# How a kernel's wait generator compares two tiles: flat intervals or partition and column ranges

**Profile.** How to read it: one execution, slowest core, us unless ns; L and a number is a source line. 1 busy time by engine, 2 the same in 40 slices (tenths; PEclk the granted TensorE clock), 3 DMA queues, 4 the chain that set the end, 5 groups by cost and what they waited for, 6 DMA issues and landing times.

```text
span 9659.5 us, 67345 instructions; the slowest of 8 cores (9630.8 to 9659.5 us)
## 1 busy us (share of the span) xinstructions
PE 5701.2 (59%) x19624; PEld 2124.0 (22%) x19624; DVE 907.3 (9%) x1188; ACT 1245.6 (13%) x2001; POOL 364.2 (4%) x653
## 2 busy tenths in 40 slices
PE   3463445454446666666666666666666666666665
PEld 2220101010012222222222222222222222222222
DVE  2363312111010000000000000000000000000000
ACT  1111121212211011010101101010110101011010
POOL 0001010000000000000000000000000000000000
PEclk9985555555558888888888888788888888888887
DMA  1000000000012222222222222222222222222222
GB/s 40 13 20 9 18 0 18 0 18 0 0 36 60 38 41 42 37 44 37 42 42 37 42 40 44 37 40 42 37 42 38 46 40 40 40 40 44 35 46 63
DMA packets 68441, 325.41 MB, mean 34 GB/s; under 512 B 7656, under 2 KB 7912, under 8 KB 50928
## 3 DMA queue, kind: packets, MB, share of 16 engines
q0 software_dynamic: 56032, 276.87, 16.5%
q1 hardware_dynamic: 12048, 44.25, 1.3%
HBM read 581.16 MB, written 16.78 MB: 62 GB/s over the span
## 4 chain that ended last, share of the span: by engine, by line
PE 57%; DMA 23%; DVE 7%; issue 5%; ACT 5%; POOL 2%; DVEq 0%; ACTq 0%; POOLq 0%; SPq 0%
PE ps L639 24%; PE ps L616 21%; DMA w2g<-w 13%; DMA w1g<-w 9%; PE ps L537 4%; ACT expS L530 4%; PE ps L523 4%; DVE msb L438 2%; POOL expS L533 2%; PE ps L549 1%; DVE msb L546 1%; DVE mcb L546 1%; PE ps L319 1%; PE ps L323 1%; PE ps L478 1%
## 5 line engine op out<-in xcount | busy, mean ns | idle before, releaser
L639 PE MATMUL ps<-w2g,hT 128*128 128x512 bf16 x8192 | 2312.7, 452 | 1440.8 <-DMA w2g<-w 1416.9
L616 PE MATMUL ps<-xnT,w1g 128*128 128x512 bf16 x8192 | 1995.4, 409 | 999.4 <-DMA w1g<-w 999.4
L639 PEld LDWEIGHTS ps<-w2g,hT 128*128 128x128 bf16 x8192 | 903.2, 112 | 2850.3 <-issue 2232.3
L623 ACT ACTIVATE hT<-ps,b1s 128x512 bf16<-128x512 f32 x1024 | 705.9, 689 | 5843.2 <-PE ps L616 5843.2
L616 PEld LDWEIGHTS ps<-xnT,w1g 128*128 128x128 bf16 x8192 | 841.8, 104 | 2150.5 <-issue 1330.2
L537 PE MATMUL ps<-expS,vsb 128*65 128x512 bf16 x640 | 388.3, 607 | 728.7 <-POOL expS L533 405.8
L659 DVE SCALAR_TENSOR_TENSOR outacc<-ps,maskc,outacc 128x512 f32<-128x512 f32 x256 | 192.1, 750 | 6563.6 <-PE ps L639 5724.3
L530 ACT ACTIVATE expS<-ps 128x512 bf16<-128x512 f32 x640 | 382.7, 598 | 1331.8 <-PE ps L523 1331.8
L523 PE MATMUL ps<-qTc,kT 64*128 64x512 bf16 x640 | 386.5, 604 | 41.0 <-DVE qTc L445 41.0
L537 PEld LDWEIGHTS ps<-expS,vsb 128*65 128x65 bf16 x640 | 83.3, 130 | 1034.0 <-issue 1034.0
L634 POOL DMA_DIRECT2D w2g<-w x256 | 135.2, 528 | 3782.1 <-PE ps L639 3704.0
(11 more groups left out here) (102 smaller groups left out, 1077.8 us busy)
## 6 DMA issues: line engine op xcount, KB each, us to landing
w1g<-w POOLq DMA_DIRECT2D x128, 1024.0 KB, 7.9
w2g<-w POOLq DMA_DIRECT2D x256, 512.0 KB, 5.2
xin<-x SPq DMA_DIRECT2D x16, 512.0 KB, 3.7
xres<-x SPq DMA_DIRECT2D x16, 512.0 KB, 4.6
out<-ocb SPq DMA_DIRECT2D x16, 512.0 KB, 3.2
outacc<-out SPq DMA_DIRECT2D x1, 8192.0 KB, 35.1
out<-outacc SPq DMA_DIRECT2D x1, 8192.0 KB, 22.0
wb<-wk POOLq DMA_DIRECT2D x1, 2048.0 KB, 17.9
```

The costliest lines, as they stand in the source:

```text
L616: em.op("tensor", (lambda wg_, fl_, k_, tok0_, pp_: lambda te: te.matmul(pp_, wg_[:, (k_ * 4 + fl_) * 128:(k_ * 4 + fl_ + 1) * 128], xnT[: ...
L623: em.op("scalar", (lambda pp_, f_, e_, ch_: lambda s: s.activation(hT[:, f_ * 1024 + ch_ * 512:f_ * 1024 + (ch_ + 1) * 512], pp_, AF.Relu, ...
L639: em.op("tensor", (lambda wg_, fl_, f_, tt_, e_: lambda te: te.matmul(P[tt_][:, 0:512], hT[:, f_ * 1024 + tt_ * 128:f_ * 1024 + (tt_ + 1) ...
```

**Old kernel.**

| | before |
|---|---|
| median of 2 runs | 9858.03 us (9778.03 to 9938.04) |
| profiled execution, its own time | 9661.06 us |
| its span, slowest core | 9659.5 us |
| span of the 8 cores | 9630.8 to 9659.5 us |
| mean granted TensorE clock of the cores | 0.765 to 0.768 |
| TensorE matmul busy | 5701.2 us (59%) |
| ScalarE, VectorE, GpSimd busy | 1245.6, 907.3, 364.2 us |
| expert stage, 2900 to 9660 us: TensorE busy | 4305.31 us of 6760.00 |

**Reference program.**

```python
xn = _layernorm(x, axis=-1)
# attention
q, k, v = (split_heads(xn @ W + b) for W, b in ((Wq, bq), (Wk, bk), (Wv, bv)))
q, k = apply_rope(q, cos, sin), apply_rope(k, cos, sin)
att = softmax(where(causal, q @ k.T / sqrt(64), -1e10))
attn = merge_heads(att @ v) @ Wp + bp
# experts
expert_idx = mod(floor(xn @ wr + br).astype(int32), 8)
for e in range(8):
    h = relu(xn @ W1[e] + b1[e])        # 2048 x 4096
    y = h @ W2[e] + b2[e]               # 2048 x 1024
    out = where(expert_idx == e, y, out)
x = x + attn + out
```

**Patch.** The helper that turns a tile's slice into a region returned one flat interval from first to last element. It now returns a range of partitions and a range of columns for two-dimensional tiles, and two regions conflict only where both ranges meet. Nothing else is changed: the same operations in the same order on each engine. The waits are computed from these regions.

```diff
     span = sum(abs(s) * (c - 1) for s, c in dims)
-    lo, hi = off, off + span
     if len(shape) == 2 and shape[0] <= 128:
         pitch = shape[1]
-        return (t.name, lo // pitch, hi // pitch, lo, hi)
-    return (t.name, 0, 127, lo, hi)
+        if dims and dims[0][0] == pitch:
+            p0 = off // pitch
+            cspan = sum(abs(s) * (c - 1) for s, c in dims[1:])
+            c0 = off % pitch
+            return (t.name, p0, p0 + dims[0][1] - 1, c0, c0 + cspan)
+        p0, p1 = off // pitch, (off + span) // pitch
+        if p0 == p1:
+            return (t.name, p0, p0, off % pitch, off % pitch + span)
+        return (t.name, 0, 127, 0, pitch - 1)
+    return (t.name, 0, 127, off, off + span)
 
 def _overlap(a, b):
-    return a[0] == b[0] and a[3] <= b[4] and b[3] <= a[4]
+    return (a[0] == b[0] and a[1] <= b[2] and b[1] <= a[2]
+            and a[3] <= b[4] and b[3] <= a[4])
```

**Outcome.** New time over old: 0.6723, so faster.

| | before | after |
|---|---|---|
| median of all executions | 9858.03 us (10 runs) | 6803.41 us (11 runs) |
| lowest | 9653.51 us | 6494.46 us |
| profiled execution, its span | 9659.5 us | 6492.4 us |
| expert stage, first w1 matmul to last w2 matmul | 2892 to 9622 us | 2842 to 6455 us |
| mean granted TensorE clock of the slowest core | 0.765 | 0.839 |

The kernel became faster: the ratio of the times is 0.6723, 95% interval 0.6708 to 0.6738.

What follows compares the result with a forecast made beforehand. It took TensorE, the expert stage's only long engine, busy 4305 us, as the bound once loads were hidden: 9660 - 2416 (loads) + 100 (bank waits) - 50 (earlier stages) = 7294, say 7280 us, range 6480 to 7480.

Steps and rivals of the forecast that it cites:

- the second case: Expert stage: TensorE holds full clock, 16384 matmuls take 3413 to 3550 us, kernel 6500 us; chance one in three.
- The main cause of the outcome: Expert stage: ranges let weight loads run two or three groups ahead under matmuls, removing about 2416 us.
- The step that failed: Expert stage: TensorE's busy time likeliest stays near 4305 us, as the granted clock averaged 0.82 there.
- The new wait: After a w2 pass: TensorE waits for VectorE to empty eight banks, adding 100 us in all.
- The stages ahead: Projections and layer norm, before the expert stage: double buffers give perhaps 50 us.
- The attention: Attention stage: a chain in TensorE's own order, which stays as it was.
- The case of a slower kernel: Expert stage: clock settles at 1.2 GHz, 16384 matmuls take 6960 us, kernel about 9900 us; held unlikely.

**Why the prediction was right in direction and too high by nearly 790 us.**

The prediction said 7280 us, within 6480 to 7480. It was reckoned from the profiled execution of the kernel before, 9660 us, and the profiled execution after took 6494 us: 786 us less than forecast, and close to the second case, 6500 us, which was given one chance in three. So the measured time lies 14 us inside the range, and only because the range had been drawn wide enough for that case. The median of all executions, 6803 us, is nearer to the forecast, but that is luck and bears out no step of it.

**The main cause of the outcome** was forecast rightly. The helper took column slices of one tile for one interval, so a weight load waited until every slice of its tile had been read, and TensorE then stood for the whole flight of the load: 999 us for w1 and 1417 us for w2. With ranges for the two weight tiles alone the span fell from 9659.5 to 6596.8 us, 3063 of the 3167 us that the whole change brought. With ranges for the w1 tile alone, w1's waits went and w2's stayed, and six of the eight cores took about 8430 us, the slowest 8531.5. I had counted 2416 us of waits for loads, and 2395 of them went; the first load of the stage, 21 us, has nothing to hide behind. TensorE's other waits before these matmuls grew from 24 to 36 us, which leaves 2383 us of idle time gained.

**The step that failed** is the busy time. I said that the time in which TensorE is busy in the expert stage, 4305 us, would likely stay, since the granted clock had averaged 0.82 there. The matmuls of that stage took 732 us less, 3576 us instead of 4308, at a granted clock of 1.00. The average was no level that the traces show held. It mixed two: matmuls 0.42 to 0.43 us apart at a granted clock of 0.50 (1.2 GHz) right behind a pause, and 48 matmuls in 10 us at 1.00 (2.4 GHz) later in a group. There were 113 pauses at w1 and 239 at w2, so the loss was 732 / 352 = 2.1 us a pause, which is what ten matmuls at 0.43 instead of 0.216 us cost. Take the pause away and its slow matmuls go with it. The prediction itself said that the lower level stands only just after a pause, and yet kept the busy time while it took the pauses away. The kernel before with its pauses filled by 9280 useless matmuls showed this by itself: with every load still exposed, the span fell by 587 us, the granted clock of the stage rose to 0.99 and the real matmuls took 3643 us. I had used the spacing at full clock for the second case only, and should have made that case the first.

The Trainium skill, "TensorE: Matmul & The Clock Gate", Part 1, is where I had found support for the wrong step: it tells of a limit at 13/16 of the clock, held while three or more cores of a die run dense matmuls. In the profiled execution this did not show: a run of 512 matmuls took 110.5 us, 0.216 us each, and over the 3613 us of the expert stage every one of the eight cores was busy with matmuls for 3544 us or more at a granted clock of 0.99 or 1.00. Held at that limit the stage's matmuls would have taken about 4350 us (an estimate from the page's figure: 16384 times 0.216 us, times 16/13), and they took 3576. For this execution the measurement decides. The same Part's account of a clock that is at half rate after idleness agrees with the traces: 0.50 behind the pauses of the kernel before, 1.00 behind the filled ones.

The chain of work that ended last in the kernel after shows how long TensorE now runs unbroken. Start, length, what, and how many:

```profile
4875.93 110.52 PE ps L624 x512
4987.37 55.81 PE ps L647 x257
5100.65 110.53 PE ps L624 x512
```

**The new wait** was of the right kind and a little too dear. I gave 100 us for TensorE waiting for VectorE to empty the eight banks, 5 us at each of 16 places and 1 to 2 us at the others. One half of the tokens takes one expert in 225 us (5100.65 - 4875.93 = 224.7), of which 1024 matmuls at 0.2159 us are 221, so all that it loses at such places is 3.7 us. Over the stage, 3613 us less 3537 us for 16384 such matmuls leave 76 us at most, all other losses included; the idle time put down to VectorE is 23.3 us of it. I had missed that VectorE's own operations also stop waiting for each other: the eight adds took 6.74 us with flat intervals for `outacc`, and 5.36 us with ranges.

**The stages ahead** gave 50 us, the size that I had guessed for double buffers in the projections and the layer norm, but not all of it from there, so part of that hit is luck. TensorE's own lines place most of it. The projection of Q gave 19 us (busy 76.3 and idle 51.8 us before, 65.5 and 43.4 after) and the output projection 9 (72.6 and 22.5, then 71.6 and 14.5). The waits of the layer norm hardly moved (165.7 and 78.0 us, then 166.9 and 76.6).

**The attention** I had said would stay. Its matmuls did: its two lines are busy 388.3 and 386.5 us before, 388.1 and 385.6 us after. Its waits moved a little. Before, the first score matmul of each of the four query chunks waited for the rotation of Q, 41.0 us in 4 waits, and after, that wait is gone. But the idle time before the value matmuls grew by 27 us, so that 14 us of it were gained. The lines of the score and the value matmuls, before and after:

```profile
L523 PE MATMUL ps<-qTc,kT 64*128 64x512 bf16 x640 | 386.5, 604 | 41.0 <-DVE qTc L445 41.0
L537 PE MATMUL ps<-expS,vsb 128*65 128x512 bf16 x640 | 388.3, 607 | 728.7 <-POOL expS L533 405.8
...
L531 PE MATMUL ps<-qTc,kT 64*128 64x512 bf16 x640 | 385.6, 603 | 0.0
L545 PE MATMUL ps<-expS,vsb 128*65 128x512 bf16 x640 | 388.1, 606 | 755.5 <-POOL expS L541 412.8
```

**The case of a slower kernel**, with the clock at its lower level throughout and 9900 us, did not come near: that level stood behind pauses, and the change took the pauses away.

**What to carry to other kernels.**

Buffers that are slices of one tile overlap nothing if the tool that places the waits sees them as one interval; the sign in a trace is a load issued just when the last matmul of the group before ends, while another slice stands free. A mean granted clock below 1 in a stage with pauses is to be taken apart before it is used: look at the matmuls right behind a pause and later in the group, and count an exposed wait as its own length plus the slow matmuls behind it. Here that second part was 732 us on top of 2383 us, nearly a third more.

**What the runs showed of the hardware.**

- Pauses of 5.7 and 8.7 us cost about 2.1 us more than their length, because TensorE came back at a granted clock of 0.50; pauses of the same length in which it ran matmuls with zero weights, and stood for only the last 1.0 to 1.5 us, cost next to nothing beyond their length: the real matmuls took 3643 us in all, against 3576 us in the kernel after, 0.2 us a pause.
- Stalls of less than 0.5 us can take the clock down when they follow each other: with ranges for the two weight tiles alone, some 7 us of one matmul every 0.85 us were followed by 6 us at a mean granted clock of 0.59. In the kernel after, 5 us of one every 0.66 us were followed by 6 us at 0.79 in one passage. The first three windows are of the former kernel, the last is of the kernel after.

```profile
3512.00:3517.00 5.00, 5.00 (x25) 2.27 (x24) 0.00 (x0) 0.00 (x0) 0.53 (x1) 1.00 0.51 84
3517.00:3525.00 8.00, 5.42 (x19) 1.66 (x17) 6.01 (x8) 0.00 (x0) 0.53 (x1) 0.82 0.46 79
3524.00:3530.00 6.00, 5.73 (x17) 2.10 (x17) 0.32 (x1) 0.00 (x0) 0.00 (x0) 0.59 0.01 1
...
3465.00:3471.00 6.00, 6.00 (x24) 2.46 (x23) 0.00 (x0) 0.00 (x0) 0.00 (x0) 0.79 0.07 12
```

- In the profiled execution after, all eight cores ran dense matmuls through the 3613 us of the expert stage at a mean granted clock of 0.99 or 1.00.
